# Sending the second image ahead of the tables and normalising image 0 before image 1's moments

### Which function is being tuned?

```python
def _layernorm(x, axis=-1, eps=1e-05):
    m = jnp.mean(x, axis=axis, keepdims=True)
    v = jnp.var(x, axis=axis, keepdims=True)
    return (x - m) / jnp.sqrt(v + eps)

# L0 conv, 12 heads of 8 channels, windows of 8 x 8
# qkv_w (288, 96), qkv_b (288,), cpb_w1 (128, 2), cpb_w2 (12, 128)
# relative position bias, by windows
table = jnp.sign(table) * jnp.log2(jnp.abs(table) + 1.0) / 3.0
h = jax.nn.relu(table @ cpb_w1.T + cpb_b1)
bias_table = (h @ cpb_w2.T).reshape(-1, HEADS)
bias = 16.0 * jax.nn.sigmoid(bias)
# the network behind it: weights as signs about the mean of a group of rows
z = wg - wg.mean()
ste = z + jax.lax.stop_gradient(jnp.sign(z) - z)
```

### What was edited?

SyncE issues image 1 directly behind image 0, and the two transfers of the tables (`lut`, `tables`) behind image 1 in place of behind image 0. VectorE's plan has the normalising of image 0 ahead of the moments of image 1. TensorE's opening has 13 products of ones in place of 12.

```diff
 PLAN_DVE = """
-a_st.0 a_st.1 a_xn.0 pads_a.0 lscale_min.0 weights_1.0 a_ss.0 a_nw.0 a_qn.0 weights_2.0 a_r1.0 a_xn.1 pads_a.1 a_lo.0
+a_st.0 a_xn.0 a_st.1 pads_a.0 lscale_min.0 weights_1.0 a_ss.0 a_nw.0 a_qn.0 weights_2.0 a_r1.0 a_xn.1 pads_a.1 a_lo.0

-WARM_START = 12
+WARM_START = 13

             for n in range(IMAGES // XPART):
                 part = slice(XPART * n, XPART * n + XPART)
                 sp.dma_start(x_all[:, part], A["x"][:, part]).then_inc(sem(f"x_in{n}"), 16)
-                if n == 0:
+                if n == 1:
                     for name in L2:
                         sp.dma_start(packed[name][:], A[name]).then_inc(sem("in2"), 16)
```

### What does the profiler show before the change?

One profiled execution on the slowest core, in us unless ns is written; L12 is line 12 of the kernel. 1 busy time (PEld: TensorE's weight loads), 2 busy tenths in 40 slices (PEclk: granted clock), 3 DMA queues, 4 the chain that ended last, 5 costly groups with the idle time before them and its releaser, 6 DMA issues.

```text
span 206.9 us, 4692 instructions; the slowest of 8 cores (205.0 to 206.9 us)
## 1 busy us (share of the span) xinstructions
PE 176.4 (85%) x1888; PEld 120.4 (58%) x1888; DVE 116.6 (56%) x323; ACT 106.4 (51%) x181; POOL 35.7 (17%) x119
## 2 busy tenths in 40 slices
PE   8639978789968687888998997788679999999993
PEld 2315446557655373687975655333435785788883
DVE  4466897746354626551668859945824882144211
ACT  2135988456313660345063654677398548836330
POOL 4500300028011001450310000000010043060400
PEclk9856999999988999999999999999999999999999
DMA  6938500000000000000000000000000000000000
GB/s 109 269 115 130 209 2 0 6 0 3 3 5 0 0 0 3 2 0 3 0 0 3 0 3 0 0 3 0 0 3 2 0 5 0 3 19 0 22 0 19
DMA packets 3185, 4.87 MB, mean 24 GB/s; under 512 B 1230, under 2 KB 2524, under 8 KB 3164
## 3 DMA queue, kind: packets, MB, share of 16 engines
q1 hardware_dynamic: 2876, 4.31, 7.9%
q10 hardware_dynamic: 288, 0.27, 0.9%
HBM read 4.27 MB, written 0.31 MB: 22 GB/s over the span
## 4 chain that ended last, share of the span: by engine, by line
PE 62%; DVE 20%; ACT 7%; issue 5%; DMA 2%; POOL 2%; SPq 1%; DVEq 0%
PE ps L1329 51%; DVE nmax_c L928 6%; PE ps L1421 4%; PE ps L1343 3%; PE ps L1338 3%; DMA x_all<-in_x 2%; ACT prob L1277 2%; DVE wprod L919 2%; DVE stacks_t L960 1%; DVE nmax_a L751 1%; ACT stacks_t L1134 1%; POOL rstd_a L499 1%; ACT stacks_t L1139 1%; DVE stats_a L607 1%; DVE prob L722 1%
## 5 line engine op out<-in xcount | busy, mean ns | idle before, releaser
L928 DVE TENSOR_REDUCE nmax_c<-ps 128x4 f32<-128x1024 f32 x18 | 21.4, 1220 | 10.7 <-PE ps L1329 10.6
L1329 PE MATMUL ps<-stacks_t 64*64 64x64 bf16 (+1 forms) x432 | 17.4, 222 | 4.9 <-DVE nmax_c L928 1.5
L1277 ACT ACTIVATE prob<-ps 128x1024 f32<-128x1024 f32 x18 | 17.6, 1031 | 5.5 <-PE ps L1329 5.3
L1338 PE MATMUL ps<-onesb 128*128 128x512 bf16 x53 | 15.4, 423 | 4.9 <-DVE wsum L659 3.3
L1329 PE MATMUL ps<-turned_x,we 128*128 128x256 f32 x72 | 18.9, 390 | 0.0
L1329 PEld LDWEIGHTS ps<-stacks_t 64*64 64x64 bf16 (+1 forms) x432 | 8.1, 103 | 18.5 <-issue 8.6
L1329 PE MATMUL ps<-we,hidden 128*128 128x96 f32 x144 | 18.3, 278 | 0.0
L1329 PEld LDWEIGHTS ps<-we,hidden 128*128 128x128 f32 x144 | 17.1, 191 | 1.6 <-issue 1.5
L1421 PE MATMUL ps<-identb,stacks 128*128 128x128 bf16 x216 | 15.2, 221 | 2.5 <-ACT stacks_t L1134 1.3
L1307 ACT ACTIVATE hidden<-ps 128x512 f32<-128x512 f32 x18 | 10.8, 599 | 10.3 <-PE ps L1329 10.3
L1421 PEld LDWEIGHTS ps<-identb,stacks 128*128 128x128 bf16 x216 | 12.9, 99 | 5.4 <-issue 2.3
(11 more groups left out here) (248 smaller groups left out, 325.8 us busy)
## 6 DMA issues: line engine op xcount, KB each, us to landing
we<-in_we SPq DMA_DIRECT2D x1, 768.0 KB, 6.3
sample<-in_sample SPq DMA_DIRECT2D x1, 672.0 KB, 7.9
we<-in_we SPq DMA_DIRECT2D x1, 576.0 KB, 7.2
conv<-in_conv SPq DMA_DIRECT2D x1, 545.0 KB, 6.7
hidden<-in_ffn SPq DMA_DIRECT2D x1, 530.0 KB, 5.4
hy<-bt_scratch SPq DMA_DIRECT2D x8, 42.4 KB
x_all<-in_x SPq DMA_DIRECT2D x3, 96.0 KB, 4.6
out<-u_hid SPq DMA_DIRECT2D x3, 96.0 KB, 1.6
```

What stands on the lines that cost most here:

```text
L928: v.tensor_reduce(dst, src, AX.X, ALU.max, negate=True).then_inc(sem("c_mx"), 1)
L1277: a.activation(prob[:, k % 4, :], flat(4 + 2 * (k % 2), 1024), ACT.Exp, scale=float(HD) ** -0.5).then_inc(sem("c_exp"), 1)
L1329: return m.matmul(o, l, r, start=start, stop=stop)
L1338: m.matmul(ps[:, bank, :].rearrange("p (r n) -> p r n", n=P), onesb[:], every, start=True, stop=True)
```

### What were the times without the change?

| what | us |
|---|---|
| median of 3 runs | 209.97 (209.78 to 210.35) |
| the profiled execution, its own time | 208.68 |
| its span on the slowest core | 206.9 |
| TensorE busy | 176.4 (85%) |
| VectorE busy | 116.6 (56%) |
| ScalarE busy | 106.4 (51%) |
| GpSimd busy | 35.7 (17%) |

### What happened to the run time?

New time over old: 0.9883, so faster.

The changed kernel takes 207.65 us (median of 4, 207.24 to 208.27), the kernel before beside it 210.16 us (209.78 to 210.60). The ratio is 0.9883 with an interval of 0.9847 to 0.9919: 1.2% faster. In the two later sets, beside the experiments, the kernel before had medians of 209.50 and 209.53 us, so the change may be worth nearer 1.9 us than the 2.5 us of this pair.

What follows compares the result with a forecast made beforehand. One chain through all engines was taken to bound the first 12 us; image 0's earlier turning and the first weight sum's end at 10.07 us both gave 1.4 us: 209.97 - 1.4 = 208.6 us. Forecast 208.5 us, range 206.8 to 209.9.

Steps and rivals of the forecast that it cites:

- the 1.4 us: Forecast gain at the start of the kernel: head sums ready at 10.1 us in place of 11.54, carried to the end.
- The start of image 0: VectorE normalises image 0 at about 5.2 us, not 7.30; TensorE turns it at 6.52, 1.47 us earlier.
- The cost of the thirteenth product: TensorE's opening: the thirteenth product of ones takes 0.43 us from what the reorder would give.
- The limit set by the first weight sum: Ahead of VectorE's head sums: keep's transfer stays at 9.52 us, the sum takes 0.55, VectorE is free at 10.07.
- A faster projection earns nothing more: Image 0's projection: a clock high for longer (0.60 at 9 to 10 us) gains nothing before the first weight sum.
- the tables, now sent behind image 1: Tables land at perhaps 6.7 us, just ahead of turned image 0; a microsecond late would eat most of the gain.
- The loss at another place of the clock: Work behind the seven later products of ones runs some 3 us longer at half clock: 210.9 us; slower, chance 0.10.
- half clock that pays: Half-clock products of ones that run at full clock after the change would give up to another microsecond.

### Why the prediction's number was right, and which of its steps were not

The prediction was 208.5 us within 206.8 to 209.9, faster with a chance of 0.77; the measured time is 207.65 us against 210.16. Its direction and range hold, but the 1.4 us came out of a sum whose main term, the time at which the first weight sum lets VectorE go, does not hold, and a term worth 1.87 us by itself, the clock in the kernel before, was put at nothing. That the size came out near was in good part luck.

The chain in question is image 0's: it is normalised, turned and projected, its squares are made, and VectorE forms the head sums from them. Ahead of the head sums in VectorE's order stands the first weight sum, which waits for two transfers of weights, the later one called keep.

**The main cause** of the shorter time is that image 0's squares no longer come late on the slowest cores, where a fall of TensorE's clock had delayed them. The kernel before let TensorE stand idle for 1.1 to 2.4 us between its opening products of ones and the turning of image 0. On some cores, not on others, the granted clock then fell to its lower level (1.2 in place of 2.4 GHz) at 7.6 to 9.2 us, and image 0's projection took 2.03 to 2.29 us in place of 1.21 (on the two other cores whose clock fell by 10.2 us it was all but done). Their head sums started at 11.4 to 12.2 us, those of the other five at 10.2 to 11.1; these cores ran to 206.5 to 206.9 us, the other five to 205.0 to 206.0. Over 14 executions with 8 cores each, 55 of the 112 core records had a mean clock under 0.970 and an average span of 207.2 us, while 44 had 0.971 to 0.975 and 205.9 us, and 13 had 0.981 or more and 205.6 us. In 12 of the 14 executions the slowest core was one of the 55. That a mean under 0.970 stands for a slow projection is read from the traces: all six cores there with such a mean had one of 2.03 us or more. The changed kernel has no such record in 32. The experiment: the kernel before with five more products of ones, so that TensorE works longer and idles less (0 to 1.8 us) ahead of a turning that comes no earlier (7.5 to 8.6 us, before 7.2 to 8.2), took 207.66 us against 209.53, ratio 0.9919 (0.9893 to 0.9945), with all projections at 1.21 us and none of 48 records under 0.970. No trace holds a core of the kernel before above 206.9 us, while the slowest cores of its 27 executions beside the experiments ran to 207.1 to 208.7; that these lost their time at the same place is inferred from their clocks, not seen.

**The start of image 0: right.** The forecast had it normalised at 5.2 us, and turned 1.47 us earlier, when the thirteenth product ends. It was normalised at 5.0 us and turned when the thirteenth product ends, 6.51 us in place of 7.99 on the core that the forecast was made on. VectorE's new order does this alone: with it and nothing else the kernel took 207.79 us, ratio 0.9919 (0.9892 to 0.9947). Sending image 1 earlier isn't needed.

**The cost of the thirteenth product: no cost at the end.** The forecast charged 0.43 us of delay. With 12 products the changed kernel took 207.82 us, no less than with 13 (207.65 us, in another set). The turning is not the last to arrive, so its delay is hidden.

**The limit set by the first weight sum: the term that was mis-sized.** The forecast took the time at which keep lets the weight sum start, 9.52 us, from one core, and let it stand; with the 0.55 us of the sum this gave head sums at 10.07 us. In the changed kernel it was 9.51 to 11.05 us over the cores, and 11.05 on that same core. There the head sums began at 11.52 us in place of 11.54: 0.02 us of the 1.4 us forecast. Over the eight cores of the two profiled executions they moved from a mean of 10.99 to 10.67 us, 0.32 us. The arrival of keep differs from execution to execution too: with 12 products in the changed kernel the weight sum started at 9.14 to 9.98 us and the head sums at a mean of 10.16 us, so the mean gain there lies anywhere from 0.3 to 0.8 us. That this wait is what swallows the rest was shown by moving the weight sum behind the head sums in the changed kernel: the head sums then started at 8.5 to 9.4 us and the kernel took 206.93 us, 0.89 us less than the changed kernel with 12 products beside it.

**"A faster projection earns nothing more": wrong for the gain.** This sentence of the forecast dismissed the clock, since in the new order the weight sum comes later than the squares. For the changed kernel that is so. But the gain is counted against the kernel before, and there the slow cores waited for the squares, not for keep. The granted clock of 0.60 at 9 to 10 us stood in the trace of before; what it cost had to be asked of the kernel before, and on the other cores. It was put at nothing, and with the early start left out altogether it measured 1.87 us (209.53 to 207.66 us with the five more products).

**Why the two ways do not add up.** An early start alone keeps most of it as well. In the changed kernel with 7 products of ones, seven of eight projections took 2.29 us and the kernel still took 208.38 us, ratio 0.9934 (0.9909 to 0.9960): the slow projections began at 7.3 to 7.9 us, and the head sums behind them at 9.9 to 11.3 us, no later than in the changed kernel (10.0 to 11.5). Eleven of its 72 core records had a mean granted clock under 0.970, and they averaged 205.5 us, where such records of the kernel before averaged 207.2. So the change both keeps TensorE working into the projection, which keeps the clock up, and starts it early enough that a low clock would mostly be hidden. Either takes the late squares off the slowest core, and both end at the same wait for keep. Which of the two did more in the changed kernel the runs don't say, as both are in it; and of the 0.7 us by which the early start alone is slower than the five more products (208.38 against 207.66 us, same set) no run shows the place.

**The rivals named.** The forecast feared that the tables, now sent behind image 1, would come late at about 6.7 us. They did on three cores, which waited 0.17, 0.32 and 0.56 us for them until 6.2 to 6.9 us, but all head sums waited for keep, so none of it reached them. The loss at another place of the clock did not come (and its 210.9 us is not the sum it is said to be: 208.6 and 3 us of longer work make 211.6). The "half clock that pays" was the real mechanism, but at the projection and not, as the forecast had it, in the seven later products of ones, which took 3.05 to 3.17 us on every core before and after.

The Trainium skill, "TensorE: Matmul & The Clock Gate", Part 1, says that the array's clock has two levels and starts at the lower one, and that one and the same kernel shows different numbers of slow products from run to run. The traces agree in kind, from core to core: seven opening products took 2.98 to 3.17 us, and twelve took 4.35 us on one core and 5.30 on another of the same execution. Why one core's clock falls and another's, after as long an idle stretch, does not, no run here settles.

### What carries over to other kernels?

On several cores, look at the stretch that a change touches on all of them, and at the slowest ones first: a clock that was low on half of the core records (55 of 112) set the slowest core in 12 of 14 executions, though the page of one core may show it as a small thing. Before counting what an earlier start brings, list everything that the next joint waits for, and take its arrival as a range over the cores; a transfer's landing read from one core (9.52 us) was 9.5 to 11.1 after the change. And a few products of ones that bridge an idle stretch can bring as much as reordering the work: here both gave a ratio of 0.9919.

### What did the runs show of the hardware that was not expected?

- An idle stretch of 1.4 to 2.4 us on TensorE, behind 4.4 to 5.3 us of products, was followed by a fall of the granted clock at 7.6 to 10.2 us on five of eight cores; the other three (idle 1.1, 1.5 and 1.7 us) had none until 12 us or later. With 17 opening products the idle stretch was up to 1.8 us and the clock was full at 6 to 12 us on all eight cores. Length of the idle stretch alone doesn't tell them apart: with 13 in the kernel before, a core that idled for 2.38 us kept its clock until 14 us, and one that idled for 2.05 us lost it at 8.5 us.
- The row of the granted clock reads 1.00 from the start of the span while the first products take 0.43 us each, the rate of the lower level (of the 17 on core 5 the first ten did, and the last seven took about half of that each); with 7 opening products it still reads 1.00 on a core whose projection takes 2.29 us. Ahead of the first change of level the durations have to be read, not the clock. So the mean clocks of that run can read too high (1.000 on the core named); a low one still shows a stretch at the lower level.
- The transfer of keep let its reader start at 8.55 to 11.05 us over the cores of these kernels, nearly all of which issue it at 3.3 to 3.5 us.
